# Masked attention in one VectorE pass, layer norms on ScalarE, one product for the denominators

## The edit

`divide`'s denominators come from one product instead of two: GpSimd adds the probabilities of the two key tiles (`add_tiles`, 128x1024) and TensorE multiplies the sum with ones (`denominators`). `relu` on ScalarE goes; VectorE reads the scores from PSUM and applies both limits in one instruction, and the scale moves into the queries' copy. Both layer norms' application and the mask's bound move from VectorE to ScalarE, for which GpSimd computes a shift. Several units stand at other places in the engines' orders.

```diff
+            def inverse_std(which, n, var, eps_ready, done, shift_done):
 
                 at_least(pool, var, ST * (n + 1))
                 nc.gpsimd.tensor_tensor(var_eps[:, which, :], mean_var[:, which, :, 1], eps[:],
                                         ALU.add).then_inc(eps_ready, 1)
-                at_least(pool, eps_ready, n + 1)
+                nc.gpsimd.tensor_tensor(minus_mean[:, which, :], zeros[:], mean_var[:, which, :, 0],
+                                        ALU.subtract).then_inc(eps_ready, 1)
+                at_least(pool, eps_ready, 2 * (n + 1))
                 nc.gpsimd.tensor_tensor(rstd[:, which, :], var_eps[:, which, :], minus_half[:], ALU.pow).then_inc(done, 1)
+                at_least(pool, done, n + 1)
+                nc.gpsimd.tensor_tensor(shift[:, which, :], minus_mean[:, which, :], rstd[:, which, :],
+                                        ALU.mult).then_inc(shift_done, 1)
...
+            def add_tiles(i, c):
+                at_least(pool, probs_ready, 8 * i + 2 * c + 2)
+                at_least(pool, sum_ready, 4 * i + c - 1)
+                nc.gpsimd.tensor_tensor(pair_sum[:, c % 2, :, :], probs[:, c % 2, 0, :, :], probs[:, c % 2, 1, :, :],
+                                        ALU.add).then_inc(pairs_ready, 1)
...
             def body(i, back=True, next1=True, next2=True):
                 if next1:
                     context_low(i + 1)
+                add_tiles(i, 0)
+                if back:
+                    inverse_std(1, i - 1, var2, eps2, rstd2, shift2)
                 expert_low(nth_half(i))
-                if back:
-                    inverse_std(1, i - 1, var2, eps2, rstd2)
+                add_tiles(i, 1)
                 output_low(i, 0)
+                if next2:
+                    inverse_std(0, i + 2, var1, eps1, rstd1, shift1)
+                add_tiles(i, 2)
                 output_low(i, 1)
-                if next2:
-                    inverse_std(0, i + 2, var1, eps1, rstd1)
...
             def scores(i, c):
                 at_least(pe, q_ready, 2 * i + c // 2 + 1)
                 at_least(pe, k_ready, 2 * i + c // 2 + 1)
-                at_least(pe, positive, 8 * i + 2 * c)
+                at_least(pe, masked, 8 * i + 2 * c)
                 for st in range(ST):
                     tile = slice(st * P, (st + 1) * P)
                     for k, (left, right) in enumerate(((0, 0), (0, 1), (1, 0))):
                 at_least(pe, probs_ready, 8 * i + 2 * c + 2)
                 at_least(pe, v_ready, ST * (i + 1))
                 at_least(pe, o_ready, 4 * i + c)
-                for what in range(2):
-                    for st in range(ST):
-                        for j in range(4):
-                            h = 4 * c + j
-                            left = ones[:] if what else v_nat[:, st, h * HEAD_DIM:(h + 1) * HEAD_DIM]
-                            last = nc.tensor.matmul(av[32 * j:32 * j + 32, what, :], left, probs[:, c % 2, st, j, :],
-                                                    start=(st == 0), stop=(st == ST - 1), tile_position=(0, 32 * j),
-                                                    skip_group_check=True)
+                for st in range(ST):
+                    for j in range(4):
+                        h = 4 * c + j
+                        last = nc.tensor.matmul(av[32 * j:32 * j + 32, 0, :], v_nat[:, st, h * HEAD_DIM:(h + 1) * HEAD_DIM],
+                                                probs[:, c % 2, st, j, :], start=(st == 0), stop=(st == ST - 1),
+                                                tile_position=(0, 32 * j), skip_group_check=True)
                 last.then_inc(av_ready, 1)
+
+            def denominators(i, c):
+                at_least(pe, pairs_ready, 4 * i + c + 1)
+                for j in range(4):
+                    last = nc.tensor.matmul(av[32 * j:32 * j + 32, 1, :], ones[:], pair_sum[:, c % 2, j, :], start=True, stop=True,
+                                            tile_position=(0, 32 * j), skip_group_check=True)
+                last.then_inc(sum_ready, 1)
 
...
                 attend(i, 0)
                 if more:
                     q_unit(n, 0)
+                denominators(i, 0)
                 scores(i, 2)
                 if back:
                     xn2t_unit(j, 0, more)
                 attend(i, 1)
                 if back:
                     gate_unit(j, more)
+                denominators(i, 1)
                 scores(i, 3)
                 if more:
                     q_unit(n, 1)
                 attend(i, 2)
                 if more:
                     k_unit(n, 1)
+                denominators(i, 2)
                 attend(i, 3)
                 if more:
                     v_unit(n, 0)
+                denominators(i, 3)
+                if more:
                     v_unit(n, 1)
 
...
+            def normalise(dst, src, which, n, shift_done, done):
+                at_least(act, shift_done, n + 1)
+                for t in range(ST):
+                    nc.scalar.activation(dst[:, t, :], src[:, t, :], ACT.Identity, bias=shift[:, which, t:t + 1],
+                                         scale=rstd[:, which, t:t + 1]).then_inc(done, 1)
+
+            def normalise1(n):
+                at_least(act, xn_turned, ST * n)
+                normalise(xn, x_in, 0, n, shift1, xn_ready)
+
+            def normalise2(j):
+                at_least(act, xn2_kept, 16 * j)
+                normalise(xn2, x1, 1, j, shift2, xn2_ready)
+
+            def make_bound(i):
+
+                at_least(act, mask_loaded, 16 * (i + 1))
+                at_least(act, masked, 8 * i)
+                nc.scalar.activation(bound[:], mask[:], ACT.Identity, bias=biggest[:, 0:1], scale=-big).then_inc(open_ready, 1)
+                at_least(act, open_ready, i + 1)
+                nc.scalar.activation(bound[:], bound[:], ACT.Identity, bias=minus_nbias[:, 0:1]).then_inc(bound_ready, 1)
...
             def queries_high(n, u):
                 at_least(act, q_done, 2 * n + u + 1)
                 at_least(act, scores_ready, 4 * (n - 1) + 2 * (u + 1))
-                copy(q_t[:, 0, 2 * u:2 * u + 2, :],
-                     psum[:, (2, 0)[u], :].rearrange("p (c s) -> p c s", c=2)).then_inc(q_high, 1)
+                nc.scalar.activation(q_t[:, 0, 2 * u:2 * u + 2, :],
+                                     psum[:, (2, 0)[u], :].rearrange("p (c s) -> p c s", c=2), ACT.Copy,
+                                     scale=scale).then_inc(q_high, 1)
...
-            def relu(i, c):
-
-                at_least(act, av_ready, 4 * i + c - 1)
-                at_least(act, scores_ready, 4 * i + c + 1)
-                for st in range(ST):
-                    nc.scalar.activation(probs[:, c % 2, st, :, :], sc[:, :, st, :], ACT.Relu,
-                                         bias=nbias[:, 0:1], scale=scale).then_inc(positive, 1)
-
             def square(i, c):
                 for st in range(ST):
                     at_least(act, masked, 8 * i + 2 * c + st + 1)
                     x = probs[:, c % 2, st, :, :].rearrange("p h s -> p (h s)")
-                    nc.scalar.activation(x, x, ACT.Square).then_inc(probs_ready, 1)
+                    nc.scalar.activation(x, x, ACT.Square, bias=nbias[:, 0:1]).then_inc(probs_ready, 1)
...
-            def body(i, back=True, more=True):
+            def body(i, back=True, more=True, more2=True):
                 j, n = i - 1, i + 1
-                relu(i, 0)
                 if more:
                     context_high(n)
                 square(i, 0)
+                if more:
+                    tokens_high(n, 0)
+                    tokens_high(n, 1)
                 expert_high(nth_half(i))
-                if more:
-                    tokens_high(n, 0)
-                relu(i, 1)
-                if more:
-                    tokens_high(n, 1)
                 square(i, 1)
+                if back:
+                    normalise2(j)
                 if more:
                     keys_high(n, 0)
                     queries_high(n, 0)
                 output_high(i, 0)
-                relu(i, 2)
+                square(i, 2)
                 if back:
                     xn2t_out(j, 0)
                     xn2t_out(j, 1)
-                square(i, 2)
                 output_high(i, 1)
                 if back:
                     gate_out(j)
-                relu(i, 3)
-                expert_high(nth_half(i) + 1)
                 square(i, 3)
                 if more:
                     queries_high(n, 1)
+                    if more2:
+                        normalise1(n + 1)
+                    make_bound(n)
                 output_high(i, 2)
                 if more:
                     keys_high(n, 1)
                     v_out(n, 0)
+                expert_high(nth_half(i) + 1)
                 output_high(i, 3)
                 if more:
...
-            def normalise2(j):
-                at_least(dve, xn2_kept, 16 * j)
 ```

(119 more changed lines are left out.)

## What the kernel has to compute

```python
def _L0_xattn_ref(iQ, iK, mask, Wq, Wkv, Wo, nbias):      # 16 heads of 32 channels
    rq = (iQ @ Wq.T).reshape(b, q, H, ADIM)
    kv = (iK @ Wkv.T).reshape(b, s, 2, H, ADIM)
    rk, rv = (kv[:, :, 0], kv[:, :, 1])
    scores = jnp.einsum('bqhd,bshd->bhqs', rq, rk) / sqrt(ADIM)
    scores = jnp.where(mask[:, None, :, :], jnp.float32(-1e+32), scores)
    t = jax.nn.relu(scores + nbias[0])
    t = t * t
    attn = t / (t.sum(-1, keepdims=True) + 1e-32)
    o = jnp.einsum('bhqs,bshd->bqhd', attn, rv).reshape(b, q, H * ADIM)
    return o @ Wo.T

# x (16, 256, 512), ctx (16, 256, 512), mask (16, 256, 256), all in f32 but the mask
x = x + _L0_xattn_ref(_layernorm(x), ctx, mask, Wq, Wkv, Wo, nbias)
x = x + _L0_ffn_ref(_layernorm(x), ...)    # 16 routed experts, 4 of them a token, and a shared one
```

## The kernel as it stood

| what | value |
|---|---|
| median of the launch | 1885.41 us |
| profiled execution | 1893.24 us, span 1891.6 us |
| busy in the whole span | PE 1664.1, DVE 1141.7, ACT 681.1, POOL 710.8 us |
| one batch of the loop | 41.8 us (the cast of the context starts at 399.24 and at 441.04 us) |
| `scores` of four heads, `attend`'s two products | 0.98, 1.07 + 1.05 us |
| `q_unit` or `k_unit`, one `v_unit` | 3.0, 2.9 us |
| VectorE `divide`: add, reciprocal, product | 0.42 + 1.75 + 0.42 us |
| VectorE mask of 128x1024, two in a group | 1.45 us each |
| ScalarE square 128x1024, two in a group | 1.06 us each |
| ScalarE copy of a 128x512 bank (`v_out`, `xn2t_out`) | 0.59 us |
| VectorE low part of a 128x512 bank | 0.68 us |
| VectorE statistics of two 128x512 tiles with aggregation | 1.6 us |

### Its profile

The page is one execution under the profiler, slowest core; times in us unless marked ns, Lnnn a source line. Parts: engine busy times, 40 slices in busy tenths (PEclk is TensorE's granted clock), DMA queues, the critical chain, the costliest instruction groups (busy, mean ns, idle before and its releaser), DMA issues. The chain is left out here.

```text
span 1891.6 us, 38571 instructions
## 1 busy us (share of the span) xinstructions
PE 1664.1 (88%) x11908; PEld 1388.2 (73%) x11909; DVE 1141.7 (60%) x1797; ACT 681.1 (36%) x1068; POOL 710.8 (38%) x891
## 2 busy tenths in 40 slices
PE   5889999999899995588948999999999999979992
PEld 4667777777777773477937888888888888868881
DVE  4777777777776765799723444444444444436785
ACT  4556666666655654201102222222222222221110
POOL 1444433344333433069312222222222222217776
PEclk9998999999999996689969999999999999999996
DMA  4465555545554455512134554565555555539987
GB/s 174 170 215 184 194 196 198 179 171 187 177 200 168 157 190 199 196 59 76 56 122 162 178 176 174 178 226 190 175 175 172 178 177 209 203 107 318 318 269 216
DMA packets 104522, 343.84 MB, mean 182 GB/s; under 512 B 12544, under 2 KB 14592, under 8 KB 99072
## 3 DMA queue, kind: packets, MB, share of 16 engines
q1 hardware_dynamic: 77216, 211.87, 31.6%
q0 software_dynamic: 27232, 131.09, 20.6%
HBM read 610.30 MB, written 132.12 MB: 392 GB/s over the span
## 5 line engine op out<-in xcount | busy, mean ns | idle before, releaser
L63 PE MATMUL up_ps<-expert_weights,rows_t 128*128 x1728 | 435.3, 401 | 11.0 <-DMA expert_weights<-weights_low 11.0
L63 PEld LDWEIGHTS up_ps<-expert_weights,rows_t 128*128 128x128 f32 x1728 | 316.7, 190 | 72.7 <-issue 11.4
L723 DVE TENSOR_TENSOR probs<-probs,bound 128x1024 f32<-128x1024 f32 x128 | 189.4, 1520 | 93.5 <-ACT probs L545 93.5
L1364 POOL DMA_INDIRECT rows<-xn_rows,token_of_place x144 | 145.5, 1010 | 223.1 <-PE rows_ps L1400 195.6
L1516 DVE TENSOR_TENSOR hidden<-up_ps,silu_g 128x256 f32<-128x256 f32 x144 | 61.2, 425 | 276.3 <-ACT silu_g L1486 276.3
L63 PE MATMUL down_ps<-expert_weights,hidden_t 128*128 x864 | 219.9, 390 | 1.0 <-DVE hidden_t L1520 1.0
L63 PEld LDWEIGHTS down_ps<-expert_weights,hidden_t 128*128 128x128 f32 x864 | 162.1, 188 | 34.9 <-issue 1.3
L1601 POOL DMA_INDIRECT picked_rows<-sorted_y,place_of x128 | 146.7, 1146 | 71.7 <-issue 38.4
L1486 ACT ACTIVATE silu_g<-up_ps 128x256 f32<-128x256 f32 x144 | 55.4, 385 | 324.9 <-PE up_ps L63 324.9
L296 POOL TENSOR_TENSOR expert_part_low<-expert_part,expert_part_high 128x1536 fp32r<-128x1536 f32 x36 | 142.4, 3955 | 69.9 <-ACT expert_part_high L579 69.9
L1476 ACT CAST rows_t<-rows_ps 128x512 fp32r<-128x512 f32 x144 | 84.6, 587 | 226.1 <-PE rows_ps L1400 226.1
(11 more groups left out here) (188 smaller groups left out, 2710.2 us busy)
## 6 DMA issues: line engine op xcount, KB each, us to landing
expert_weights<-weights_high POOLq DMA_DIRECT2D x144, 1536.0 KB
expert_weights<-weights_low POOLq DMA_DIRECT2D x144, 1536.0 KB
sorted_y<-result SPq DMA_DIRECT2D x144, 256.0 KB, 2.0
expert_part<-in_w_experts SPq DMA_DIRECT2D x36, 768.0 KB, 6.5
weights_high<-expert_part_high SPq DMA_DIRECT2D x36, 768.0 KB, 3.3
weights_low<-expert_part_low SPq DMA_DIRECT2D x36, 768.0 KB, 4.0
ctx_in<-in_ctx_t SPq DMA_DIRECT2D x16, 512.0 KB, 4.0
x_in<-in_x SPq DMA_DIRECT2D x16, 512.0 KB, 6.0
```

What stands on the lines that cost most here:

```text
L63: instruction = nc.tensor.matmul(out, left, right, start=(first and n == 0 and k == 0), stop=(last and n == len(pairs) - 1 and k == 2))
L723: nc.vector.tensor_tensor(x, x, bound[:, st:st + 1, :].to_broadcast([P, 4, S]), ALU.min).then_inc(masked, 1)
L1364: pool.indirect_dma_start(rows[:, b % 4, :], None, xn2_rows, bass.IndirectOffsetOnAxis(ap=plan["token"][:, b:b + 1], axis=0), bounds_check ...
```

## A guess before measuring

TensorE was taken to set the pace in the attention stage. Per batch -2.2 + 8.7 + 4.5 + 2 + 1.2 - 0.5 = +13.7 us, over about 15 batches some +205 us: 2085 us, range 2010 to 2150.

## Measured

New time over old: 1.1471, so slower.

The changed kernel takes 2165.99 us (2162.97 to 2170.67, four runs) beside 1886.15 us for the kernel before, measured with it (four runs): ratio 1.1471, 95% interval 1.1441 to 1.1501. The forecast was slower, 2085 us in 2010 to 2150; the time lies 16 us above that range.

What follows compares the result with a forecast made beforehand.

Steps and rivals of the forecast that it cites:

- 8.7 us before the last denominators: TensorE, after the first value unit, waits for copy 0.59, cast 1.48, subtraction 3.9, addition 2.65: 8.7 us with hops, every batch.
- about 6 us before the gate: Copies of the turned tokens stand behind the third group's square; the gate's wait grows from 1.5 to about 6 us, +4.5.
- 2.9 us before the fourth attend: Group three's denominators directly precede the fourth attend, which waits out a division, 2.9 us instead of about 1: +2.
- a wait grown by 1.2 us before the second attend: The second attend loses 1.2 us a batch, in the same way as the fourth attend, which waits out a whole division.
- Its terms for waits: New TensorE waits a batch: +8.7, +4.5, +2 and +1.2 us, with some 0.5 us of existing waits gone.
- the granted clock: A lower granted clock in TensorE's gaps can add to the time; no size was given.
- the removed products: Halving the products with ones on TensorE in the attention stage saves 0.54 us a group, 2.2 us a batch.
- The strongest way to the other side: Fourth denominators wait for nothing, gate finds copies done: 16 x 2.2 = 35 us saved, about 1850 us; chance of faster 0.06.

## Looking back

### Why the prediction was nearly right in its waits and wrong in its size

**The main cause, shown.** Two instructions' places in the order of ScalarE. The cast of the second expert half stood behind the copy of the new values, and GpSimd's addition for the last denominators behind that half; the copies that the gate reads stood behind a square that needed a division and more. With only these two moved back, the changed kernel falls from 2165.99 to 1936.48 us; the kernel before takes 1886 to 1891 us beside them. The first alone is worth 142 us (2023.9 us, one run), the second alone 96 us (2070.03 us, one run).

**The waits: nearly right.** The prediction walked each engine's order and added up the durations: 8.7 us before the last denominators, measured 8.0; about 6 us before the gate, measured 5.5; 2.9 us before the fourth attend, measured 2.96; a wait grown by 1.2 us before the second attend, measured 1.06 against 0.33 before. Its terms for waits come to 15.9 us a batch (8.7 + 4.5 + 2 + 1.2 - 0.5); idle time grew by 14.7 us, from 2.8 to 17.5 in the mean of ten batches. The 0.7 us too much in the first is GpSimd's: its subtraction took 3.42 us and its addition 2.34, not 3.9 and 2.65.

**The failed step: the granted clock had no term.** The prediction let TensorE's busy time fall by 2.2 us a batch for the removed products; of the clock it said that it "can add" and added nothing. Busy time rose by 3.6 us a batch, from 40.4 to 43.9 in the mean of ten. That is 5.8 us missed, less the 1.2 by which the waits were priced too high: 4.6 us a batch, 69 us over 15 batches. The change cost 280 us where the sum had 205.

A lower clock costs nothing in a wait; it costs behind it, where the products run slower. In one batch the gate took 3.60 us instead of 1.96, two groups' denominators 1.08 instead of 0.64, the scores 1.65 instead of 0.98, the query unit 4.86 instead of 3.14 and the second value unit 4.12 instead of 3.06: 1.64 + 0.88 + 0.67 + 1.72 + 1.06 = 6.0 us of slow work. The kernel before has slow work too, but less: its ten batches were busy for 40.36 us in the mean, the one at clock 1.00 for 38.39, so by this estimate 2.0 us. The clock's term is the difference, about 4.0 us a batch or 60 us in the launch, the larger part of the miss.

That idle time causes it was shown by filling the two gaps with 100 unread products a batch: the clock of a batch rose from 0.83 to 0.97 (0.94 in every third), a batch shrank from 61.44 to 57.52 us, and the kernel became 59 us faster, at 2107.31. The Trainium skill (TensorE: Matmul & The Clock Gate, What's actually happening) puts it as "the default state is throttled, and activity releases the throttle"; the trace agrees, with 0.50 right after a wait of 5.5 us and 1.00 under steady work. The same page (HAM oscillation — how this bites in real kernels) describes a loop whose every turn waits and then starts at the low clock; here the query unit's 4.86 us beside 3.14 in each batch is that case.

**The removed products: a term too large.** The prediction took 0.54 us a group, 2.2 us a batch. A group's product takes 0.64 us at full clock, as one, and 1.07 as two, so 0.43 us, 1.7 us a batch. The new order takes most of that back. With both moves in place and two products again, TensorE was busy for 39.74 us in a batch at clock 1.00; the kernel before, with the same products in the old order and at 1.00, for 38.39. Work that stood together now stands apart: from its start to the next unit's, the value unit took 5.71 us in one piece and 2.99 twice in two, and a group's two products 1.86 us one behind the other and 1.00 twice apart. So some 0.4 us a batch are left of the 2.2 (1.7 less 1.35); the 1.8 us too much are the rest of the miss. Even that was not kept where the clock fell: with both moves in place, one product and two gave about the same time (1.0241 and 1.0248 times the kernel before, the second between 1.0177 and 1.0320); with one the clock of ten batches was 0.91, with two 1.00 in the execution profiled.

**The strongest way to the other side** (the last sums ready early and the gate's copies done, about 1850 us) did not occur. With both moves its conditions were nearly met, no wait for a sum and 0.25 us before the gate, and the kernel took 1936.48 us: the fourth attend's wait of 2.96 us and the slow work behind the waits stayed. With both moves and the third group's denominators put ahead of the key unit, so that the division runs under it, the kernel took 1876.84 us, ratio 0.9948 (0.9933 to 0.9964).

**What stays open.** Which waits lower the clock. With the gate's wait cut from 5.5 to 0.25 us, behind one of 1.06 before the second attend, the query unit still took 4.79 us. In the kernel before the same place has waits of 0.24 to 0.33 and 1.49 us in batch after batch, and the query unit took 3.00 us in one batch and 3.84 to 5.18 in the others of the steady stretch. The length of the last gap does not decide alone. Nor does work bring the clock back at once: in the changed kernel TensorE was busy without a gap from 506.43 to 516 us, behind the gate's wait, and the clock stayed at 0.50. How much work stands between the gaps may matter too, as the two products suggest. No run separated these further. With both moves 1886 us had been expected and 1936.48 were measured; no run splits those 50 us between the slow stretch behind the gate and the slow work behind the fourth attend's wait (attend 1.93 us instead of 1.07, value unit 3.73 instead of 3.06).

### What to carry to other kernels

Before moving work to an engine with slack, write down for each unit moved what stands ahead of it in that engine's order and which engine waits for what stands behind it: here 8 us a batch hung on one cast that ran off the critical path before. Price a new wait on TensorE at its length and the slow work behind it; here 13.5 us in two waits came with 6 us of slow work a batch, where the kernel before had about 2. Take the batch that you measure from several: the one used here was the shortest. When removing matrix products from a stage with gaps, look at the granted clock as well, since with one product in place of two it was 0.91 here instead of 1.00, and nothing was gained. Work split into pieces costs something as well, 1.35 us a batch here.

### What the runs showed of the hardware, unexpected

- Unread products made a kernel faster: 100 more of 128x256 a batch, 59 us less in the whole.
- GpSimd and VectorE held each other up in the kernel before, and no longer in the changed one. There the expert half's subtraction took 3.51 us or, where it met the mask on VectorE, 4.82, and the mask, 1.2 us alone, took 3.72 for two where it met a subtraction:

```profile
403.72 3.51 POOL L296 TENSOR_TENSOR expert_part_low<-expert_part,expert_part_high 128x1536 fp32r<-128x1536 f32 x1 [0.71 <-ACT expert_part_high L579]
405.73 3.72 DVE L723 TENSOR_TENSOR probs<-probs,bound 128x1024 f32<-128x1024 f32 x2
...
425.43 2.35 DVE L723 TENSOR_TENSOR probs<-probs,bound 128x1024 f32<-128x1024 f32 x2
426.31 4.82 POOL L296 TENSOR_TENSOR expert_part_low<-expert_part,expert_part_high 128x1536 fp32r<-128x1536 f32 x1 [1.91 <-ACT expert_part_high L579]
```

  The changed mask reads one of its operands from PSUM. The subtraction's mean went from 3972 to 3464 ns, with none above 3530, the context's from 2655 to 2413 ns, and the mask's from 1445 to 1277 ns, although its median rose, from 1218 to 1275. The Trainium skill (GPSIMD Engine Reference, 1. Specifications) has GpSimd's SBUF interfaces shared with VectorE, with contention when VectorE reads two inputs from SBUF; the trace agrees, though no run changed the operands alone.
- The layer norm's application is slower on ScalarE than it was on VectorE: 804 ns beside 544 ns for 128x512. It was off the path and cost nothing that shows.
